# Padded opening matmuls and one load of x in a two-layer attention kernel

### Which function is being tuned?

```python
# layer 0
h = group_norm(x, gamma, beta)                       # 8 groups, eps 1e-3
q = h @ wq + bq;  k = h @ wk + bk;  v = h @ wv + bv
attn = softmax(einsum('bhwc,bHWc->bhwHW', q, k) * 32 ** -0.5)   # over 1024 positions
x1 = h + einsum('bhwHW,bHWc->bhwc', attn, v) @ wp + bp
# layer 1, on tokens of x1
q = x1 @ Wf + bf;  k = x1 @ Wg + bg                  # 4 columns each
v = x1 @ Wh + bh
out = gamma * (softmax(q @ k.T) @ v) + x1
```

### What was edited?

The weights `w_all`, `h`, `x_st` and `g_st` get 128 rows; the G matmuls give 128 columns, with zero weights in the rows and columns added. `x_rep` and its two loads are gone: `h`, the rounded rows and the rest rows are made from `x_stats`, quarter by quarter (which moves data between partition groups), the rounded rows by ScalarE, their second copy by VectorE, the rest by GpSimd, two blocks of it ahead of the power that gives `rstd`. The layer-1 token weights come with `pack_b` and are written into `w_all` by ScalarE instead of GpSimd. Memsets move: `h` and `w_all` to VectorE, `k_st` and `kq` later on GpSimd. The order lists of all engines are new; the fillers are 8, 4 and 5 instead of 9, 6 and 9.

```diff
-    "Z9@0 E0@0 Z6@0 N0@0 W0@0 Z9@0 G0@0 G3@0 G1@0 V1@0 S3@0 S0@0 V0@0 S1@0 S2@0 G2@0 V2@0 S7@0 M0@0 S6@0 S5@0 X0@0 "
+    "Z8@0 E0@0 Z4@0 N0@0 W0@0 Z5@0 G0@0 G1@0 G3@0 V0@0 S0@0 S2@0 S3@0 V2@0 S1@0 G2@0 V1@0 M0@0 S7@0 S6@0 S4@0 X0@0 "
...
-        w_all = sb("w_all", [KROWS, XROWS + VH])
-        h = sb("h", [KROWS, N])
-        x_st = sb("x_st", [XROWS, N], F32R)
-        g_st = sb("g_st", [XROWS, N], F32R)
+        w_all = sb("w_all", [P, P + VH])
+        h = sb("h", [P, N])
+        x_hi = sb("x_hi", [P, STATS], F32R)
+        x_st = sb("x_st", [P, N], F32R)
+        g_st = sb("g_st", [P, N], F32R)
...
-            sp.dma_start(x_stats[:, :], xq_in).then_inc(xq_loaded, 16)
-            sp.dma_start(x_rep[:, half(0)], x_in[:, half(0)]).then_inc(x_loaded[0], 16)
-            sp.dma_start(x_rep[:, half(1)], x_in[:, half(1)]).then_inc(x_loaded[1], 16)
+            sp.dma_start(x_stats[:, :], x_in).then_inc(x_loaded, 16)
...
+            act.wait_ge(x_loaded, 16)
+            nc.scalar.copy(x_st[0:C, block_cols(0)], x_stats[quarter(0), 0:STATS]).then_inc(hi_made, 1)
             nc.scalar.copy(avg[:, :], avg_ps[:, 0:P])._wait_ge(avg_full, 1).then_inc(avg_kept, 1)
+            nc.scalar.copy(x_st[0:C, block_cols(1)], x_stats[quarter(1), 0:STATS]).then_inc(hi_made, 1)
+            nc.scalar.copy(x_hi[2 * C:P, :], x_stats[2 * C:P, 0:STATS]).then_inc(hi_made, 1)
+            nc.scalar.copy(x_st[0:C, block_cols(2)], x_stats[quarter(2), 0:STATS]).then_inc(hi_made, 1)
+            nc.scalar.copy(x_st[0:C, block_cols(3)], x_stats[quarter(3), 0:STATS]).then_inc(hi_made, 1)
...
-                    gate(nc.tensor.matmul(bank[0:XROWS, 0:BLOCK], w_nat, h[:, block_cols(i)], start=True, stop=True),
+                    gate(nc.tensor.matmul(bank[:, 0:BLOCK], w_nat, h[:, block_cols(i)], start=True, stop=True),
...
+            nc.vector.memset(h[:, :], 1.0).then_inc(rows_set, 1)
+            nc.vector.memset(w_all[:, :], 0.0).then_inc(rows_set, 1)
...
+            def dup(b):
+                nc.vector.tensor_copy(x_st[X_DUP, block_cols(b)], x_stats[quarter(b), 0:STATS]).then_inc(dup_made, 1)
+
+            dup(0)
+            dup(1)
...
+            dup(2)
+            dup(3)
...
-                    nc.vector.tensor_scalar(h[0:C, block_cols(i)], x_rep[0:C, block_cols(i)], gn_scale[0:C, 0:1],
-                                            gn_shift[0:C, 0:1], ALU.mult, ALU.add)._wait_ge(
-                        x_loaded[i * BLOCK // HALF], 16).then_inc(h_made["dve"], 1)
+                    nc.vector.tensor_scalar(h[0:C, block_cols(i)], x_stats[quarter(i), 0:STATS],
+                                            gn_scale[quarter(i), 0:1], gn_shift[quarter(i), 0:1], ALU.mult,
+                                            ALU.add).then_inc(h_made, 1)
...
+            low(0, x_st[quarter(0), block_cols(0)].bitcast(F32))
+            pool.wait_ge(dup_made, 2)
+            low(1, x_st[quarter(1), block_cols(1)].bitcast(F32))
             nc.gpsimd.tensor_tensor(rstd[:, :], group_var[:, :], half_pow[:, :], ALU.pow)._wait_ge(
                 var_done, 1).then_inc(rstd_done, 1)
             pool.wait_ge(rstd_done, 1)
+            pool.wait_ge(hi_made, 3)
+            low(2, x_hi[quarter(2), :].bitcast(F32))
+            low(3, x_hi[quarter(3), :].bitcast(F32))
```

More of the change, by code:

```diff
@@ L44 @@
 KROWS = C + 1
-XROWS = STACK + 2
-COPIES = 2 * C
 GROUP = 32
@@ L57 @@
 STATS = N // QUARTERS
+X_DUP = slice(C, 2 * C)
 JOBS = (
@@ L73 @@
 Q_COLS, Q_WIDTH = columns((("x", STATS), ("gn", 2), ("near", 1)))
-B_COLS, B_WIDTH = columns((("qn", KROWS), ("k0", XROWS), ("v0", KROWS), ("p0", VW)))
-C_COLS, C_WIDTH = columns((("turn", 2 * TURN), ("token", TOKEN), ("gamma", 1)))
+B_COLS, B_WIDTH = columns((("qn", KROWS), ("k0", P), ("v0", KROWS), ("p0", VW), ("token", TOKEN), ("gamma", 1)))
+C_COLS, C_WIDTH = columns((("turn", 2 * TURN), ("gamma", 1)))
 def block_cols(b):
@@ L99 @@
 ACT_ORDER = (
[4 rows of a table removed]
[4 rows of a table added]
 ).split()
 DVE_ORDER = (
[4 rows of a table removed]
[4 rows of a table added]
 ).split()
 POOL_ORDER = (
-    "c0@1 l3@0 l0@0 l1@0 l2@0 f0@0 "
+    "c0@1 f0@0 "
 ).split()
@@ L131, in job_after @@
     return next((i for i in range(j + 1, len(JOBS[l])) if JOBS[l][i][0] == JOBS[l][j][0]), None)
-HI_ORDER = [s for s in ACT_ORDER if s[0] in "hg"]
+G_ORDER = [s for s in ACT_ORDER if s[0] == "g"]
 O_KEPT = [s for s in ACT_ORDER if s[0] == "o"]
@@ L138 @@
 W_ORDER = [s for s in ACT_ORDER if s[0] == "w"]
-LOW = {e: [s for s in order if s[0] == "l"] for e, order in (("dve", DVE_ORDER), ("pool", POOL_ORDER))}
-H_BLOCKS = {e: [s for s in order if s[0] == "x"] for e, order in
-            (("dve", DVE_ORDER), ("pool", POOL_ORDER), ("act", ACT_ORDER))}
+H_BLOCKS = [s for s in DVE_ORDER if s[0] == "x"]
 MAXIMA = [s for s in DVE_ORDER if s[0] == "F"]
@@ L148, with attention_layers @@
 GN_PARTS, GN_ROW, GN_OFF, GN_SPREAD, GN_SCALE, GN_SHIFT = range(1, 7)
-def attention_layers(nc, xq_in, x_in, e_in, id_in, b_in, c_in, out):
+def attention_layers(nc, x_in, e_in, id_in, b_in, c_in, out):
     with ExitStack() as ctx:
@@ L169, in attention_layers @@
         x_stats = sb("x_stats", [P, Q_WIDTH])
-        x_rep = sb("x_rep", [COPIES, N])
         members = sb("members", [GROUPS, P])
@@ L186, in attention_layers @@
         gn_shift = sb("gn_shift", [P, 1])
-        w_all = sb("w_all", [KROWS, XROWS + VH])
-        h = sb("h", [KROWS, N])
-        x_st = sb("x_st", [XROWS, N], F32R)
-        g_st = sb("g_st", [XROWS, N], F32R)
+        key_scale = sb("key_scale", [P, 1])
+        w_all = sb("w_all", [P, P + VH])
[3 more added lines that the diff above has]
+        g_st = sb("g_st", [P, N], F32R)
         vh = sb("vh", [P, KT, VH])
@@ L206, in attention_layers @@
         out_sb = sb("out_sb", [P, KT, C])
-        xq_loaded = sem("xq_loaded")
-        x_loaded = [sem(f"x_loaded{i}") for i in range(HALVES)]
+        x_loaded = sem("x_loaded")
         e_loaded = sem("e_loaded")
@@ L215, in attention_layers @@
         zeros_set = sem("zeros_set")
+        rows_set = sem("rows_set")
         pool_set = sem("pool_set")
         fill_set = sem("fill_set")
-        gamma_done = sem("gamma_done")
+        turn_done = sem("turn_done")
+        token_done = sem("token_done")
         gn_step = sem("gn_step")
@@ L228, in attention_layers @@
         w_kept = sem("w_kept")
-        h_made = {e: sem(f"h_made_{e}") for e in H_BLOCKS}
-        hi_done = sem("hi_done")
-        lo_made = {e: sem(f"lo_made_{e}") for e in LOW}
+        h_made = sem("h_made")
+        hi_made = sem("hi_made")
+        dup_made = sem("dup_made")
+        lo_made = sem("lo_made")
+        key_made = sem("key_made")
+        g_made = sem("g_made")
         a_full = sem("a_full")
@@ L251, in attention_layers @@
         near = x_stats[:, Q_COLS["near"]]
-        w_nat = w_all[:, 0:XROWS]
-        w_vh = w_all[:, XROWS:XROWS + VH]
-        w_token = w_all[:, XROWS + VW:XROWS + VH]
+        w_nat = w_all[:, 0:P]
+        w_vh = w_all[:, P:P + VH]
+        w_token = w_all[0:KROWS, P + VW:P + VH]
         def in_a(s):
@@ L266, in bank_b, with quarter @@
             return ring_b[in_b(s) % NB]
-        def half(i):
-            return slice(i * HALF, (i + 1) * HALF)
+        def quarter(i):
+            return slice(i * C, (i + 1) * C)
         def tile(t):
@@ L303, in _ @@
                 if kind == "n":
-                    nc.scalar.copy(w_all[:, 0:XROWS + VW], nat_ps[0:KROWS, 0:XROWS + VW])._wait_ge(
+                    act.wait_ge(rows_set, 2)
+                    nc.scalar.copy(w_all[0:KROWS, 0:P + VW], nat_ps[0:KROWS, 0:P + VW])._wait_ge(
                         nat_full, 1).then_inc(w_kept, 1)
[L307 to L316, removed]
-                elif kind == "g":
-                    nc.scalar.activation(g_st[:, block_cols(i)], bank_a("G" + s[1:])[0:XROWS, 0:BLOCK], ACT.Copy,
-                                         scale=gn_scale[0:XROWS, :])._wait_ge(
-                        a_full, in_a("G" + s[1:]) + 1).then_inc(hi_done, 1)
+                elif kind == "u":
+                    act.wait_ge(rows_set, 2)
+                    nc.scalar.copy(w_token[:, 0:VALUE[0]], w("token")[:, 0:VALUE[0]])._wait_ge(b_loaded, 16).then_inc(
+                        token_done, 1)
+                    nc.scalar.mul(w_token[:, slice(*VALUE)], w("token")[:, slice(*VALUE)], w("gamma")).then_inc(
+                        token_done, 1)
+                elif kind == "k":
+                    act.wait_ge(pool_set, 3)
+                    nc.scalar.copy(key_scale[0:STACK, :], gn_scale[0:STACK, :])._wait_ge(gn_step, GN_SCALE).then_inc(
+                        key_made, 1)
+                elif kind == "g":
+                    if G_ORDER.index(s) == 0:
+                        act.wait_ge(key_made, 1)
+                    nc.scalar.activation(g_st[:, block_cols(i)], bank_a("G" + s[1:])[:, 0:BLOCK], ACT.Copy,
+                                         scale=key_scale[:, :])._wait_ge(
```

(123 more changed lines are left out.)

### What did one profiled run look like?

The page is one execution under the profiler, slowest core; times in us unless marked ns, Lnnn a source line. Parts: engine busy times, 40 slices in busy tenths (PEclk is TensorE's granted clock), DMA queues, the critical chain, the costliest instruction groups (busy, mean ns, idle before and its releaser), DMA issues.

```text
span 61.9 us, 1335 instructions; the slowest of 8 cores (56.9 to 61.9 us)
## 1 busy us (share of the span) xinstructions
PE 57.6 (93%) x485; PEld 48.5 (78%) x485; DVE 37.2 (60%) x110; ACT 31.0 (50%) x70; POOL 10.0 (16%) x20
## 2 busy tenths in 40 slices
PE   0999999999999999999999999999999999999920
PEld 0757556888688989998998788988899898988800
DVE  1561562527265874499930849989989696106840
ACT  0720903630322381594743983648485597959300
POOL 4970688793000000000000000000000000000000
PEclk9999999999999999999999999999999999999999
DMA  0685000000000000000000000000000000000121
GB/s 0 113 98 179 2 0 0 0 0 0 0 0 0 11 0 0 0 0 0 0 5 11 0 0 0 5 0 0 0 0 11 0 0 0 0 0 11 21 42 21
DMA packets 1746, 0.82 MB, mean 13 GB/s; under 512 B 1187, under 2 KB 1612, under 8 KB 1740
## 3 DMA queue, kind: packets, MB, share of 16 engines
q1 hardware_dynamic: 1536, 0.64, 5.8%
q10 hardware_dynamic: 204, 0.10, 0.8%
HBM read 0.61 MB, written 0.13 MB: 12 GB/s over the span
## 4 chain that ended last, share of the span: by engine, by line
PE 93%; DVE 1%; issue 1%; DVEq 0%
PE o_ps L511 27%; PE ring_a L462 17%; PE ring_b L485 14%; PE o_ps L412 10%; PE ring_b L442 6%; PE ring_a L433 6%; PE ring_b L472 5%; PE ring_a L535 2%; PE ring_a L524 2%; PE ring_a L528 1%; PE ring_a L415 1%; PE ring_b L424 1%; PE ring_b L426 1%; DVE zeros L542 0%; DVE out_sb L679 0%
## 5 line engine op out<-in xcount | busy, mean ns | idle before, releaser
L591 DVE TENSOR_REDUCE mx_part<-ring_a 128x2 f32<-128x512 f32 x32 | 20.9, 687 | 6.5 <-PE ring_a L462 6.3
L359 ACT ACTIVATE probs<-ring_b 128x512 f32<-128x512 f32 x32 | 17.2, 598 | 3.8 <-PE ring_b L485 3.3
L511 PE MATMUL o_ps<-probs,vh 128*64 128x128 f32 x128 | 9.1, 295 | 0.0
L462 PE MATMUL ring_a<-x_st,g_st 98*128 98x256 f32 x32 | 8.6, 386 | 0.0
L511 PEld LDWEIGHTS o_ps<-probs,vh 128*64 128x64 f32 x128 | 7.6, 148 | 0.9 <-ACT probs L359 0.2
L511 PE MATMUL o_ps<-probs,tokens 128*64 128x128 f32 x128 | 8.1, 277 | 0.0
L412 PE MATMUL o_ps<-zeros 128*128 128x256 bf16 x27 | 6.1, 401 | 1.6 <-DVE zeros L542 1.6
L511 PEld LDWEIGHTS o_ps<-probs,tokens 128*64 128x64 f32 x128 | 6.9, 137 | 0.7 <-issue 0.3
L462 PEld LDWEIGHTS ring_a<-x_st,g_st 98*128 98x128 f32 x32 | 6.5, 266 | 0.9 <-issue 0.7
L462 PE MATMUL ring_a<-k_st,q_st 96*128 96x256 f32 x32 | 6.7, 306 | 0.0
L485 PE MATMUL ring_b<-g_st,x_st 98*128 98x256 f32 x32 | 6.4, 315 | 0.0
(11 more groups left out here) (70 smaller groups left out, 54.0 us busy)
## 6 DMA issues: line engine op xcount, KB each, us to landing
x_rep<-x_rep_in SPq DMA_DIRECT2D x2, 128.0 KB, 4.7
x_stats<-x_stats_in SPq DMA_DIRECT2D x1, 129.5 KB, 2.4
out<-out_sb SPq DMA_DIRECT2D x4, 32.0 KB, 1.9
pack_c<-pack_c_in SPq DMA_DIRECT2D x1, 109.5 KB, 4.3
ident<-ident_in ACTq DMA_DIRECT2D x1, 64.0 KB, 4.4
pack_b<-pack_b_in ACTq DMA_DIRECT2D x1, 29.4 KB
members<-members_in ACTq DMA_DIRECT2D x1, 4.0 KB
```

The lines of the kernel that those rows point to most:

```text
L359: nc.scalar.activation(probs[j % NP][:, :], bank_b(s)[:, :], ACT.Exp, scale=SCALE[l])._wait_ge(b_full, in_b(s) + 1).then_inc(b_free, 1)
L462: last = nc.tensor.matmul(bank[:, t * BLOCK:(t + 1) * BLOCK], queries[:, tile(b * BLOCK_TILES + t)], keys[:, block_cols(k)], start=True, s ...
L511: last = nc.tensor.matmul(o_ps[g % NO][q * VW:(q + 1) * VW, 0:BLOCK // 2], values, probs[O_ORDER.index(s) % NP][:, q0:q0 + BLOCK // 2], st ...
L591: nc.vector.reduce_max(mx_part[l][:, block_tiles(b), k:k + 1], bank_a(s)[:, :].rearrange("p (t k) -> p t k", k=BLOCK), AX)._wait_ge(a_full ...
```

### How long did it take before?

| | before |
|---|---|
| device time, median of 2 runs | 64.06 us (63.71 to 64.41) |
| device time of the profiled execution | 63.42 us |
| its span, slowest core (core 5) | 61.9 us |
| spans of the 8 cores | 56.9 to 61.9 us |
| TensorE matmul busy | 57.6 us, 93% |
| VectorE, ScalarE, GpSimd busy | 37.2, 31.0, 10.0 us |
| chain that ended last | TensorE 93%, VectorE 1% |
| loads of x | 129.5 KB (2.4 us to land) and 2 x 128 KB (4.7 us) |

### Did it help?

The kernel now needs 9.0% less time.

| | before | after |
|---|---|---|
| device time, median | 64.24 us (63.51 to 64.47, 10 runs) | 58.33 us (58.05 to 58.66, 11 runs) |
| ratio after to before | | 0.910, 95% interval 0.907 to 0.914 |
| device time of the profiled execution | 63.42 us | 58.14 us |
| its span, slowest core | 61.9 us | 56.5 us |
| spans of the 8 cores | 56.9 to 61.9 us | 55.7 to 56.5 us |

The account below looks back on a forecast made before the run. TensorE, with 93% of the chain of waits, was taken to set the end through its clock level in the opening. The terms -5.0 - 2.0 + 1.7 - 0.5 = -5.8 us took 64.06 to 58.3 us, range 56.0 to 61.3.

Parts of the forecast that it names:

- Slow cores rise near 13 us instead of after 20 us: TensorE in the opening: slow cores go from 1.2 to 2.4 GHz after the first G and V work, near 13 us.
- the fuller array of G, V, S and X counts as activity: Layer-0 opening: matmuls filling all rows and columns count as activity for the clock, while their time at a given clock stays.
- The relapse costs a fast core 2 us: Core 3's fall to clock 0.50 from 14 to 18 us costs perhaps 2 us, which the change wins back.
- a rise at 13 us costs 1.7 us: A late core that stays slow until 13 us pays back about 1.7 us of the relapse's gain.
- Four fillers fewer are worth 0.9 us: Ahead of G: four filler matmuls fewer, at 0.233 us each on a slow core, save 0.9 us.
- copies and waits take 0.4 us of it: VectorE copies ahead of the scale, and new waits, take some 0.4 us of the fillers' 0.9 us.
- the second load of x is off the path: Opening: dropping the second load gains nothing, since h waits for the statistics.
- the 0.5 us for the rest: Fewer fillers, less the new copies and waits, enter the sum as 0.5 us gained.
- 5.0 us for bringing the slow cores down to the fast one: Slowest core's end falls from 61.9 us to the fast core's 56.9 us, a gain of 5.0 us.
- The way to the other side: Zero rows don't count, cores stay slow until 20 us, GpSimd's subtractions delay scale and h some 0.7 us: 64.8 us.

### Why was the prediction right, and where a term of it was off?

**The main cause.** The kernel gained 5.9 us because the G and V matmuls of the opening, which filled 33 of the array's 128 rows, fill 128 now, and that brings TensorE to 2.4 GHz on all 8 cores between 11.5 and 13.4 us. Before, six of the eight cores of the traced execution stayed at 1.2 GHz until 22.5 to 25 us and the slowest of them set the time. The number that shows it: the kernel before with the padding and nothing else took 57.58 us against 64.36 us; the kernel after with the padding taken out took 63.67 us. Rows are what counts: with G still giving 128 columns but G and V back on 33 rows it took 63.08 us.

**"Slow cores rise near 13 us instead of after 20 us": right.** After the change a pair of G matmuls at 14.5 us takes 0.70 us on the slowest core; before it took 1.17 us at 16.9 us. The eight cores rose between 11.5 and 13.4 us, and their spans came down to 55.7 to 56.5 us, the slowest by 5.4 us. The Trainium skill, "TensorE: Matmul & The Clock Gate", section "What's actually happening", says that the throttled state is the default and that activity releases it. The traces agree: the fillers at 6.5 us run at 1.2 GHz on seven of eight cores of the kernel after, and the rise comes behind them. They add a number: at equal start, equal order and equal moving columns, the V matmuls on 33 or on 128 rows decided between 63.52 and 58.33 us.

**That the fuller array of G, V, S and X counts as activity: right for G and V, not needed for S and X.** With S and X back on 98 rows the kernel took 58.09 us, no more than with all of them full. With G and V back on 33 rows it took 63.08 us, with V alone back on 33 rows 63.52 us.

**"The relapse costs a fast core 2 us, a rise at 13 us costs 1.7 us": mechanism right, both sizes low.** With the padding alone one core was at 2.4 GHz before G and never fell back; it ended at 54.0 us. The kernel before's fast core, which fell back to 0.50 from 14 to 18 us, ended at 56.9 us: 2.9 us for the relapse. Two cores of the kernel with the padding alone that rose only near 13 us ended at 56.3 us: 2.3 us for the late rise. These are single cores, the first pair compared across two kernels. The two sizes nearly cancel (0.6 us against 0.3 us in the sum). In the traced execution no core of the kernel after had the early rise and kept it: core 6 was fast at 6 us, had nothing to multiply from 6.7 to 8.4 us, and shows a granted clock of 0.61 from 8 to 10 us.

**"Four fillers fewer are worth 0.9 us, copies and waits take 0.4 us of it": this step failed.** G did start earlier, 8.40 against 8.79 us, but what it waited for was no longer the fillers: the first block of h was ready at 8.3 us, and the array idled for 0.68 us. With the four fillers put back the kernel took 57.74 us, not 59.2 us (58.33 + 0.9), and core 0 rose two microseconds earlier: the gap without matmuls seems to delay the rise. The chain of waits of the kernel after, core 0, in order of time (start, duration in us, what), shows what h waits for now:

```profile
3.89 0.71 DVE off_row L560
...
5.02 0.28 DVE x_st L570
...
5.33 0.30 DVE x_st L570
...
5.76 0.73 POOL x_st L707
...
6.62 0.58 POOL rstd L716
...
7.62 0.65 DVE h L593
```

The new copies of the key stack on VectorE and the new subtraction on GpSimd now stand in the chain ahead of the power that gives rstd. Before, TensorE filled this whole stretch on its slow cores with fillers and matmuls. All that the change does beside the padding was forecast at 0.5 us gained. On the kernel with narrow matmuls it measured a ratio of 0.995 (0.989 to 1.001), some 0.3 us gained and not clear of zero; on padded matmuls the kernel with the rest of the change (58.33 us) was slower than the one without it (57.58 us). All 4 runs of the latter lie below all 11 of the former, but the two were not timed side by side and the intervals of their ratios overlap (0.884 to 0.912, 0.907 to 0.914), so this loss of some 0.7 us is likely and not proved. Most of it seems to go with the fillers: with four put back the kernel took 57.74 us, within 0.2 us of 57.58 us. That the second load of x is off the path was right, as the kernel with the padding alone still had it.

**The number was luck in part.** The forecast of 58.3 us against 58.33 us is closer than its terms. The relapse was 0.9 us too small and the late rise 0.6 us too small, with opposite signs, and the 0.5 us for the rest was more likely a loss than a gain on padded matmuls. What carried the forecast is its largest term, 5.0 us for bringing the slow cores down to the fast one.

**The way to the other side**, that zero rows do not count as activity and h comes 0.7 us later (64.8 us), didn't come: h did come 0.5 us later (8.3 against 7.8 us), but the clock rose. Rows of `w_all` that are all zero, against rows of `h` that are all one, were enough. What would happen with other values in those rows wasn't tried. Full rows of zeros in both operands were there before: 24 filler matmuls on 128 rows between 1.6 and 8.9 us left six of eight cores at 1.2 GHz. Whether their values or the small matmuls between them are the reason, no run shows.

### What carries over to other kernels?

Compare cores before engines: when some cores of an even load end 5 us sooner, find an instruction that takes half the time there and look at what ran before it. A matmul with few contraction rows costs as much time as a full one (six G matmuls at 1.2 GHz: 2.88 us on 33 rows, 2.91 us on 128) and, at the start of a kernel, may leave the clock down; fill its rows with zero weights where the operands allow it, and keep the array busy up to the first real matmul (four fillers in a gap of 0.7 us: 57.74 against 58.33 us, likely and not proved). On several cores the slowest decides, so what raises only some of them is worth next to nothing (63.52 against 64.32 us).

### What did the runs show of the hardware that was not expected?

- The record's granted clock read 1.000 on cores whose matmuls ran at 1.2 GHz for over 20 us (2.88 us for six G matmuls, 1.51 us on a fast core). On core 5 of the kernel before it read 1.000 on both sides of the rise near 25 us as well, so a reading of 1.000 can stand for either level.
- Identical programs with equal starts part: with V alone narrow, 2 of 8 cores rose at 11.3 and near 12 us and ended at 56.2 and 56.5 us, the others rose after 22 us and ended at 60.9 to 61.8 us.
- A VectorE subtraction of one column took 0.71 us instead of 0.16 us while GpSimd subtracted in SBUF beside it. Timeline of the kernel after, core 0:

```profile
3.87 0.72 POOL L707 TENSOR_TENSOR x_st<-x_stats,x_st 32x256 fp32r<-32x256 f32 x1 [1.54 <-ACT x_st L301]
3.89 0.71 DVE L560 TENSOR_TENSOR off_row<-bn_row,x_stats 128x1 f32<-128x1 f32 x1
```

  Both end at 4.6 us: VectorE stood until GpSimd was done. In the kernel before (core 5) the same subtraction took 0.16 us while GpSimd ran a memset, which only writes:

```profile
3.38 0.96 POOL L690 MEMSET kq<- 128x1024 f32 x1
...
4.16 0.16 DVE L548 TENSOR_TENSOR off_row<-bn_row,x_stats 128x1 f32<-128x1 f32 x1
```

  The Trainium skill, "SBUF — State Buffer", section "Who interferes with whom", says that a VectorE instruction with two SBUF inputs contends with a GpSimd instruction that reads SBUF, not with one that only writes it, and calls the shared ports an exclusive lock; these four rows agree. Two of the four h blocks, beside GpSimd's later subtractions, took 0.63 and 0.83 us and the other two 0.41 and 0.40 us, against 0.39 to 0.41 us before; why was not tested. The subtraction and the first h block sit in the chain that releases G, where the first block of h is ready 0.5 us later than before (8.3 against 7.8 us). What that costs was not measured by itself.
